# An order of work changed on three engines: comparison, node-block matmuls and packing in a graph layer's edge loop

**Profile.** The page is one execution under the profiler, slowest core; times in us unless marked ns, Lnnn a source line. Parts: engine busy times, 40 slices in busy tenths (PEclk is TensorE's granted clock), DMA queues, the critical chain, the costliest instruction groups (busy, mean ns, idle before and its releaser), DMA issues.

```text
span 567.6 us, 9725 instructions
## 1 busy us (share of the span) xinstructions
PE 502.2 (88%) x3040; PEld 428.5 (75%) x3040; DVE 408.9 (72%) x1095; ACT 252.1 (44%) x648; POOL 420.0 (74%) x431
## 2 busy tenths in 40 slices
PE   7789899889989889998998899899899799899982
PEld 7478788777877767886877777788688688778871
DVE  5377776777777767778777777777777767777882
ACT  4234344445444434544544454344354444435531
POOL 9677777777777777777777777777777777777750
PEclk9689799999999999999999999899899989989996
DMA  9822222233223232223223223222222323322320
GB/s 299 319 66 72 67 65 68 68 78 78 69 73 76 71 76 74 70 75 74 68 75 77 72 74 75 73 70 75 73 70 74 75 68 76 79 67 76 76 61 23
DMA packets 31118, 47.02 MB, mean 83 GB/s; under 512 B 8418, under 2 KB 22370, under 8 KB 30922
## 3 DMA queue, kind: packets, MB, share of 16 engines
q0 software_dynamic: 19968, 34.11, 24.5%
q1 hardware_dynamic: 10228, 10.82, 5.9%
q10 hardware_dynamic: 864, 1.41, 0.7%
HBM read 42.20 MB, written 4.10 MB: 82 GB/s over the span
## 4 chain that ended last, share of the span: by engine, by line
PE 86%; issue 8%; DMA 2%; DVE 1%; SPq 0%; ACT 0%; POOL 0%; DVEq 0%; POOLq 0%
PE s_ps L755 40%; PE w_ps L746 24%; PE h_ps L737 16%; DMA xin<-xr 2%; PE o_ps L451 1%; PE o_ps L445 1%; PE o_ps L456 1%; PE o_ps L458 1%; PE o_ps L447 1%; PE w_ps L317 1%; PE h_ps L329 0%; PE s_ps L329 0%; PE o_ps L329 0%; PE w_ps L331 0%; DVE l_sb L359 0%
## 5 line engine op out<-in xcount | busy, mean ns | idle before, releaser
L726 POOL DMA_INDIRECT y<-l_table,idx x416 | 405.0, 974 | 129.4 <-issue 119.1
L755 PE MATMUL s_ps<-mark,prod 128*128 128x40 f32 (+1 forms) x1664 | 232.6, 297 | 47.6 <-issue 44.4
L755 PEld LDWEIGHTS s_ps<-mark,prod 128*128 128x128 f32 x1664 | 213.2, 193 | 62.4 <-issue 62.3
L825 ACT ACTIVATE ye<-y,attr 128x160 f32<-128x160 f32 x416 | 161.7, 421 | 120.5 <-DMA y<-l_table,idx 118.4
L746 PEld LDWEIGHTS w_ps<-w,h 100*128 100x128 f32 x832 | 147.1, 196 | 56.0 <-issue 56.0
L746 PE MATMUL w_ps<-w,h 100*128 100x192 f32 x832 | 157.5, 333 | 0.0
L816 ACT ACTIVATE h<-h_ps 100x512 f32<-100x512 f32 x104 | 61.9, 595 | 142.0 <-PE h_ps L737 142.0
L737 PE MATMUL h_ps<-basis,w 128*100 128x512 f32 x208 | 114.2, 632 | 2.3 <-ACT h L816 1.5
L898 DVE TENSOR_TENSOR y1e<-y,attr 128x384 f32<-128x384 f32 (+1 forms) x105 | 58.3, 555 | 58.8 <-DMA y<-l_table,idx 36.3
L881 DVE TENSOR_TENSOR mark<-mark,attr 128x480 f32<-128x480 f32 x104 | 68.6, 660 | 28.9 <-DMA y<-l_table,idx 28.4
L944 DVE TENSOR_TENSOR sums<-sums,s_ps 128x200 f32 x104 | 37.0, 356 | 39.4 <-PE o_ps L458 36.7
(11 more groups left out here) (88 smaller groups left out, 169.3 us busy)
## 6 DMA issues: line engine op xcount, KB each, us to landing
y<-l_table,idx POOLq DMA_INDIRECT x416, 2.6
xin<-xr SPq DMA_DIRECT2D x1, 2000.0 KB, 11.3
basis<-basis_t SPq DMA_DIRECT2D x100, 20.0 KB
l_table<-l_sb SPq DMA_DIRECT2D x6, 320.0 KB, 4.7
normed_out<-xin SPq DMA_DIRECT2D x23, 80.0 KB
xq<-xt ACTq DMA_DIRECT2D x3, 320.0 KB, 4.6
xq<-xt SPq DMA_DIRECT2D x3, 320.0 KB, 6.2
attr<-attr_in SPq DMA_DIRECT2D x1, 768.0 KB, 5.5
```

Source lines behind the costliest of these rows:

```text
L726: pool.indirect_dma_start(y[:, s, t, :], None, table, bass.IndirectOffsetOnAxis(ap=idx[:, i * TILES + t:i * TILES + t + 1], axis=0)).then_ ...
L755: mm = pe.matmul(s_ps[:, b, plane * WIN:(plane + n) * WIN], prod[:, b, t, col:col + P], mark[:, b, t, 0:n, :].rearrange("p k w -> p (k w)" ...
L825: act.activation(ye[:, b, t, :], y[:, s, t, :], ACT.Copy, scale=attr[:, bass.ds(i * A_GROUP + t, 1)]).then_inc(ye_ready, 1)
```

**Starting point.**

- time, median of 3: 566.96 us (565.73 to 568.42)
- the profiled execution, its own time: 569.25 us
- its span: 567.6 us
- its granted TensorE clock, mean: 0.959
- TensorE matmuls (PE), busy: 502.2 us, 88%
- GpSimd (POOL), busy: 420.0 us, 74%
- VectorE (DVE), busy: 408.9 us, 72%
- ScalarE (ACT), busy: 252.1 us, 44%

**Computes.**

```python
h = relu(edge_length_embedded @ W_fc1 / sqrt(10)) * sqrt(2)
w0, w1, w2, w3 = split(h @ W_fc2 / sqrt(100), (64, 64, 32, 32))
y0, y1 = l0[edge_src], l1[edge_src]               # x through W_l1, gathered by source
m0 = w0 * y0 * e0                                 # e0, e1: the edge's four attributes
m1 = (w1 * y0)[:, :, None] * e1[:, None, :]
m2 = (w2 * e0)[:, :, None] * y1
m3 = w3 * einsum('eud,ed->eu', y1, e1) / sqrt(3)
s0, s1, s2, s3 = (segment_sum(m, edge_dst) / 4 for m in (m0, m1, m2, m3))
o0 = (s0 @ W_l2_00 + s3 @ W_l2_10) / sqrt(96)
o1 = (s1 @ W_l2_01 + s2 @ W_l2_11) / sqrt(96)     # per component
return layernorm(x + self_interaction(x) + 0.5 * concat(o0, o1))
```

**Change tried.** Three orders change; no instruction is added or taken away.

- VectorE: the next group's one-hot comparison (`hot`) stands behind the first of the four products, ahead of the second and third. Before, it stood behind the third.
- TensorE: a block's work (`product`) is cut in two. `own` (the two matmuls of the node's own features) comes one group earlier, at its old place between `radial_out` and `by_target`; `finish` (the wait for the packing, and three matmuls on the sums) is first in the next group's iteration, ahead of `radial_in`.
- ScalarE: the block's two packing copies stand between the second and the third of the group's four scalings. Before, they stood ahead of all four.

```diff
+    def finish(self, pe, b):
         pe.wait_ge(self.packed, 2 * (b + 1))
         self.plain(pe, b)
         self.packs(pe, b)
+    def product(self, pe, b):
+        self.own(pe, b)
+        self.finish(pe, b)
...
             for i in range(SLOTS, GROUPS - SLOTS):
+                if block_due(i - 1) is not None:
+                    nodes.finish(pe, block_due(i - 1))
                 radial_in(i + 2, (i + 2) % SLOTS, i % 2, False)
                 radial_out(i + 1, (i + 1) % 2, False)
-                b = block_due(i - 1)
-                if b is not None:
-                    nodes.product(pe, b)
+                if block_due(i) is not None:
+                    nodes.own(pe, block_due(i))
                 by_target(i, i % 2, False)
...
-        def scale_y(i, s, b, first):
+        def scale_y(i, s, b, first, due=None):
             if not first:
                 act.wait_ge(prod_ready, (n0 + i - 1) * STEPS)
             for t in range(TILES):
+                if t == TILES // 2 and due is not None:
+                    pack(due, i - 1)
                 act.wait_ge(y_in[s][t], (n0 + i - s) * (16 // SLOTS) + 16)
...
-                b = block_due(i - 1)
-                if b is not None:
-                    pack(b, i - 1)
...
-                scale_y(i, i % SLOTS, i % 2, False)
+                scale_y(i, i % SLOTS, i % 2, False, block_due(i - 1))
...
-                products(i, s, b, 0, TILES, prod_ready)
+                product_own(i, s, b, 0, TILES, prod_ready)
                 hot(i + 1, (i + 1) % 2, i == 0)
+                products_scaled(i, b, 0, TILES, prod_ready)
                 product_dot(b, 0, TILES, dot_ready, i + 1, prod_ready)
```

More of the change, by code:

```diff
@@ L459, in packs @@
                   skip_group_check=True).then_inc(self.o_made, 1)
-    def product(self, pe, b):
-        self.own(pe, b)
+    def finish(self, pe, b):
         pe.wait_ge(self.packed, 2 * (b + 1))
@@ L789, in tensor @@
         for i in range(GROUPS - SLOTS, GROUPS - 1):
+            if loaded and block_due(i - 1) is not None:
+                nodes.finish(pe, block_due(i - 1))
             if i + 2 < GROUPS:
@@ L792, in tensor @@
             radial_out(i + 1, (i + 1) % 2, False)
-            if loaded and block_due(i - 1) is not None:
-                nodes.product(pe, block_due(i - 1))
+            if loaded and block_due(i) is not None:
+                nodes.own(pe, block_due(i))
             by_target(i, i % 2, False)
@@ L910, in dots, with product_own, products_scaled @@
             total(b, lo, hi, y1e_made, dot_made, count)
-        def products(i, s, b, lo, hi, prod_made):
+        def product_own(i, s, b, lo, hi, prod_made):
+            dve.wait_ge(w_made, n0 + i + 1)
+            dve.tensor_tensor(prod[:, b, lo:hi, C_W1Y0:PRODUCTS], w_ps[:, b, lo:hi, MUL0:2 * MUL0],
+                              y[:, s, lo:hi, 0:MUL0], ALU.mult).then_inc(prod_made, 1)
+        def products_scaled(i, b, lo, hi, prod_made):
             n = hi - lo
[L914 to L917, removed]
+            w0, w2 = (w_ps[:, b, lo:hi, c:c + m] for c, m in ((0, MUL0), (2 * MUL0, MUL1)))
             if loaded:
@@ L925, in products @@
                               ALU.mult).then_inc(prod_made, 1)
+        def products(i, s, b, lo, hi, prod_made):
+            product_own(i, s, b, lo, hi, prod_made)
+            products_scaled(i, b, lo, hi, prod_made)
         def product_dot(b, lo, hi, dot_made, count, prod_made):
```

**Predicted.** The prediction took GpSimd's gathers as the bound: 18.6 us before them, 531.4 of gathers and gaps, 17.6 after, in a 567.6 us span. With a change of 0.0 it forecast 566.8 us, range 564.5 to 569.0.

**Effect.** Run time went down by 1.0%.

The kernel takes 563.59 us (median of 7 runs, 561.86 to 565.45), beside 568.42 us for the kernel before in the same comparison (7 runs, 565.73 to 569.82): ratio 0.9899, interval 0.9866 to 0.9931. The profiled execution's span fell from 567.6 to 562.1 us, by 5.5 us.

A forecast was written before the change was run, and what follows sets the result against it.

The forecast's parts named there:

- the gathers set the time: GpSimd never pauses: 416 gathers take 405.0 us, with 0.30 us issue gaps between them; TensorE, 88% busy, is not the bound.
- the stretch behind the last gather: From the last gather to the span's end, 17.6 us, claimed to stay because the last groups keep their order.
- TensorE's and ScalarE's new orders move only idle time: Inside the group loop, TensorE idles 44.4 us before the segment-sum matmuls; reordering only shifts idle time, change 0.0 us.
- nothing of VectorE's new order reaches GpSimd: VectorE may finish marks earlier, but gathers wait only for products four groups back, which never shows: change 0.0 us.
- The sum of 531.4 us from first to last gather: GpSimd's timeline from 18.62 to 550.05 us, against 529.5 us for gathers and gaps alone; claimed unchanged.
- The way to slower that was named: VectorE's traffic stretches one gather in each of 104 groups by 0.08 us: 8.3 us more, 575 us; slower by over 0.5%: 0.07.

**Why the prediction was wrong.**

The forecast was 566.8 us, no change; 563.59 us was measured, 1% less than the kernel before. The main cause is the comparison's new place, where it seldom runs when a gather starts and so no longer holds one: with it moved alone the kernel took 0.9931 of the time before (0.9898 to 0.9964), and its gathers 398.5 us, against 398.3 us with the whole change and 405.0 us before. With TensorE's and ScalarE's new orders alone the ratio was 1.0028 (0.9996 to 1.0059).

- **That the gathers set the time: right.** GpSimd's gathers follow one another with the same 0.30 us gaps in every trace. Of the 5.5 us that the span lost, the gathers gave 6.7; the stretch behind the last gather took 1.1 back (1.0 of it behind VectorE's last instruction) and the start 0.1. The stretch behind the last gather was forecast to stay; it lies between 17.6 and 19.0 us in the six traces, and what moves it is not shown.
- **That TensorE's and ScalarE's new orders move only idle time: right.** With these alone, the idle time before VectorE's addition to `sums` fell from 39.4 to 3.3 us, and the time did not fall.
- **That nothing of VectorE's new order reaches GpSimd: wrong.** This is the step that failed. It followed only the semaphores, and between the gathers there is no wait. But a gather that starts while VectorE runs an instruction with both inputs in SBUF is held inside its own duration, until about 0.13 us before that instruction's end. Behind the third product, the comparison was running at the start of 65 of 416 gathers (or began within 0.02 us behind it), and these took 3.64 us more than 945 ns each; ahead of the second product there were 12 such gathers, and 0.20 us. With its first operand in PSUM and the old order, 67 gathers started under it and lost 0.08 us together, and the kernel took 0.9935 of the time before (0.9905 to 0.9964).
- **The sum of 531.4 us from first to last gather: 524.7 after.** 3.4 us of the difference are the comparison's own. Another 2.2 us are, by the start times, a knock-on: a gather lengthened by 0.1 us lets the next start just behind the multiplication into `mark` instead of just ahead of it, and that one is held for up to 0.48 us. Seven gathers were held by this in the trace before, three of them in turn behind one that this had made late, and none in that after. With the comparison's first operand in PSUM and the old order, the time that gathers lost under the two multiplications fell as well, from 8.0 to 4.3 us, so part of it does hang on the comparison's hold. The last 1.1 us are left unassigned; in the two kernels with the comparison behind the third product and both its inputs in SBUF, the loss under the two multiplications together was 8.0 and 8.1 us, but it was shared out differently.
- **The way to slower that was named** was that VectorE's traffic might stretch the gathers. The mechanism was the right one, with the sign missed: the stretch stood in the kernel before (mean 974 ns, median 946), and the question to ask of its trace was what VectorE ran when a long gather began.

The Trainium skill, page "SBUF — State Buffer", section "Who interferes with whom", says that a VectorE instruction with two SBUF inputs contends with a GpSimd instruction that reads SBUF, since its second input comes through a read interface that the two engines share. The traces agree for these gathers, which read their indices from SBUF: held by the comparison and the two multiplications, free once one input of each came from PSUM (of the 12.65 us that the gathers took beyond 945 ns each, 0.99 us were left). The section "SBUF: two separate sides" of that page of the Trainium skill says that whichever starts first gets the shared pair of ports for its whole instruction, and that the other fully blocks. For the gather's side the traces differ, and the measurement decides: a multiplication that started 0.07 us behind a gather's start took the usual 0.66 us, though the gather ran for 0.94 us.

**What to carry to other kernels.**

Where an engine works without a pause, compare the mean of its instructions with their median: 974 against 946 ns over 416 gathers was about 12 us, 2% of this kernel. Look up what the neighbouring engine ran at the start of each long one; an instruction off the critical path can cost time through what it occupies, with no semaphore in sight. Then move it away from the starts, or better give it another source for one operand: with one operand of the comparison and of both attribute multiplications read from PSUM copies, the kernel took 558.31 us beside 568.92.

**What the runs showed of the hardware.**

The hold of a gather by a VectorE instruction with both inputs in SBUF is sharp. Over the gathers that were held by 0.2 us or more it ends 0.12 to 0.13 us before VectorE's record does, and an instruction with less than about 0.1 us left at a gather's start costs nothing. Who starts first decides, within some 0.04 us: gathers that begin just ahead of such an instruction run at 945 ns, and so do, over five traces, all 41 that begin up to 0.035 us behind its start; of those that begin over 0.04 us behind its start, with more than 0.15 us of it left, every one is held. Close to that edge VectorE pays instead: the multiplication into `mark` takes 0.72 us if it begins 0.035 us ahead of the gather, 0.68 us if it begins 0.01 us behind, and its usual 0.66 from 0.03 us behind on. So a gather seems to need what the two share for a very short time only. Reading one operand from PSUM cost VectorE nothing: the comparison took 314 ns on the mean (321 before), the multiplication into `mark` 650 (660 before).
